# Moving a chain of small VectorE operations from the attention heads into the MLP slots ahead of them

## The chip, the cores and the metric

The kernel runs on one core of a Trainium2 chip. The metric is the device time of one execution in microseconds (us), lower is better. The engines are named as in the profile: PE is TensorE, DVE is VectorE, ACT is ScalarE, POOL is GpSimd, and SP issues the DMAs.

## The reference, cut to what matters

An adaLN block: a modulated full attention, and then two layers of windowed attention with a gated MLP. The change lies in the two layers. Per layer, on 4 sequences of 1024 tokens with D = 256, 8 heads of 64:

```
h = shift_token(x); q, k, v = split(h @ wqkv)           # 8 heads each
q = q / |q| * q_scale ;  k = k / |k| * k_scale          # l2norm over 64
q, k = rotary_xpos(q, k)
o = softmax(8 * q @ k_window.T) @ v_window              # own and previous 128 tokens
x = x + o @ wo
h = layernorm(shift_token(x)) * lg + lb
a, g = split(h @ w1 + b1);  x = x + (a * gelu(g)) @ w2 + b2
```

The change concerns `1 / |q|` and `1 / |k|`, the inverse norms.

## The kernel before, in words

A unit is 128 tokens of one sequence in one layer: 64 units. Four units make a group (QUAD = 4), so there are 16 groups, 8 to a layer. Each engine's program is written out by hand as a list of calls in one fixed order, and an engine executes its list strictly in that order; semaphores make one engine wait for another.

A group has two phases. First come twelve rounds of heads, `for r in range(EARLY)`: round r takes one pair of heads of one unit through scores (PE, `scores`, L1178), the masked row minimum with the additions (DVE, `minima`, L1528), the exponentials with their sums (ACT, `exps`, L1337), the reciprocal of the sums (DVE, `inverse`, L1536), the product with it (POOL, `probabilities`, L1737), the transposition and the product with the values (PE). Then come sixteen slots, `for k in range(SLOTS)`. They hold the last four rounds, the MLP of the group in twelve pieces (PE `hidden`, ACT `gelu`, DVE `up_out` L1588, ACT `u_split`, DVE `u_split` L1594, PE `outputs`), and the projections of the next group's four units (PE `qkv`). With the projections goes the preparation of the next group's q and k: ACT squares them, DVE adds the squares up (`sums`, L1495, slots 3, 6, 11 and 13), POOL multiplies by the rotary tables (`trig`, L1725 twice and L1730 once, slots 4, 7, 12 and 14, each after the sums of its unit), and DVE makes the inverse norms from the sums (`norms`, L1501, with `rsqrt`, L89 to L94) and applies them (`rotated`, L1512 and L1514).

`norms(q)` serves two units. It is a chain of 12 DVE operations on 128x32 numbers, each of which waits for the one ahead of it: a maximum, a shift, a subtraction and three Newton steps of three operations. For a group's first two units the call stands in slot 8 of the group in front. For its last two units it stands behind the second round of heads (r = 1). What it makes is first used in `rotated`, called in rounds 3 and 5.

Four PSUM banks A0 to A3 serve both the heads' scores and the MLP's `hidden`. The scores of round 0 take A0 and A1 and can start when `up_out` of MLP piece 10 has read these; those of round 1 take A2 and A3 behind `up_out` of piece 11. PE's list at the start of the heads is scores of rounds 0 and 1, `outputs` of pieces 6 to 8, scores of rounds 2 and 3, `outputs` of pieces 9 to 11. Round 2 of the scores waits until `minima` of round 0 has read the bank. On DVE the slots end with the last `up_out` and `u_split` and one `y_out` (L1601), then the `minima` of the heads follow.

Of the kernel before, what the change touches and what calls it, by code (L numbers as in the profile page):

```python
# [85 lines left out]
def rsqrt(dve, link, y, v, a):  # L86


    link(dve.tensor_scalar(a.bitcast(U32), v.bitcast(U32), 1, None, ALU.logical_shift_right))  # L89
    link(dve.tensor_scalar(y.bitcast(I32), a.bitcast(I32), -1.0, float(MAGIC), ALU.mult, ALU.add))  # L90
    for _ in range(3):
        link(dve.scalar_tensor_tensor(out=a, in0=y, scalar=-0.5, in1=y, op0=ALU.mult, op1=ALU.mult))
        link(dve.tensor_tensor(a, a, v, ALU.mult))
        link(dve.scalar_tensor_tensor(out=y, in0=a, scalar=1.5, in1=y, op0=ALU.add, op1=ALU.mult))  # L94
# [895 lines left out]
def layers_block(nc, io, scratch, out, ident, cols):  # L990
# [3 lines left out]
    with ExitStack() as ctx:  # L994
# [130 lines left out]
        def head(first, r):  # L1125

            return first + r // PAIRS, r % PAIRS
# [355 lines left out]
        def _(eng):  # L1483
# [13 lines left out]
            def norms(q, also=None):  # L1497

                w.wait_ge(sq_used, 2 * q + 2)
                n = 4 * LH  # L1500
                link.done(eng.tensor_scalar(ss[:, q % 2, 0:n], ss[:, q % 2, 0:n], NORM_EPS ** 2, None, ALU.max))  # L1501
                if also is not None:
                    j = 2 * (also % 2)
                    link.done(eng.tensor_scalar(ss[:, q % 2, n:n + 2], mv[:, j:j + 2, 1], LN_EPS, None, ALU.add))
                    n += 2
                link.wait()
                rsqrt(eng, link, rn[:, q % 2, 0:n], ss[:, q % 2, 0:n], ra[:, 0:n])

            def rotated(n):
                w.wait_ge(trig_ready, 3 * n + 3)  # L1510
                a = t1[:, n % 2]
                eng.tensor_tensor(a, a, t2[:, n % 2], ALU.add).then_inc(t2_used, 1)  # L1512
                w.wait_ge(t2_used, n + 1)
                eng.tensor_tensor(a, a, rn[:, (n // 2) % 2, 2 * LH * (n % 2):2 * LH * (n % 2) + 2 * LH].unsqueeze(2).to_broadcast([P, 2 * LH, HD]),  # L1514
                                  ALU.mult).then_inc(rot_ready, 1)

            def minima(n, c):
                R = PAIRS * n + c
                filled(w, "s", R)
                w.wait_ge(par_loaded, 16 * 3)  # L1520
                w.wait_ge(w2_ready, 2)
                if R >= SS:
                    filled(w, "p_t", R - SS)
                own, prev = n % KS, (n - 1) % KS
                keep = mask[:, 0, 0:P] if windows(n) == 1 else mask[:, int(own > prev), :]
                for e in range(2):
                    ps = banks[f"A{2 * (R % 2) + e}"]
                    eng.tensor_tensor_reduce(sm[:, R % SS, e, 0:P * windows(n)], ps[:, 0:P * windows(n)], keep, 1.0, 3.0e38,  # L1528
                                             ALU.add, ALU.min, nb[:, R % SS, e:e + 1]).then_inc(sm_ready, 1)

            def inverse(n, c):
                R = PAIRS * n + c
                w.wait_ge(ex_ready, 2 * R + 2)
                if R >= SS:
                    w.wait_ge(pn_ready, R - SS + 1)
                eng.reciprocal(rinv[:, R % SS, :], rsum[:, R % SS, :]).then_inc(ri_ready, 1)  # L1536

            def o_split(n):
                w.wait_ge(ohi_ready, n + 1)
                eng.tensor_tensor(o_lo[:, n % 2].rearrange("p c n -> p (c n)"), banks["O"][:, :],  # L1540
                                  o_hi[:, n % 2].rearrange("p c n -> p (c n)").bitcast(F32), ALU.subtract).then_inc(o_ready, 1)
# [55 lines left out]
            def y_out(q):  # L1597
                ps = filled(w, "y", q)
                w.wait_ge(xb_ready, 2 * q + 2)
                y = yb[:, 2 * (q % 2):2 * (q % 2) + 2, :].rearrange("p a d -> p (a d)")  # L1600
                eng.tensor_tensor(y, ps[:, :], y, ALU.add).then_inc(y_ready, 1)  # L1601
# [21 lines left out]
            for g in range(-1, GROUPS + 1):  # L1623
                first, following, m0 = QUAD * g, QUAD * (g + 1), HC * g
                ahead = following < UNITS
                if g == GROUPS:
                    y_out(2 * g - 1)
                    break
                if g >= 0:
                    for r in range(EARLY):  # L1630
                        if r == 8:
                            o_split(first)
                        if r == 4 and g >= 1:
                            y_out(2 * g - 1)
                        if r >= 2 and r % 2 == 0:
                            inverse(*head(first, r - 2)), inverse(*head(first, r - 1))
                        minima(*head(first, r))
                        if r == 1:
                            norms(first // 2 + 1)
                        if r in (3, 5):  # L1640
                            rotated(first + 2 + (r - 3) // 2)
                        if r == 9:
                            residual(first)
                        if r == 11 and ahead:
                            h_split(following)
                        if g == GL:
                            for i in W_1.get(r - 1, ()):
                                piece_1(i)
                for k in range(SLOTS):
                    r = EARLY + 2 * k  # L1650
                    if k in (5, 8) and ahead:
                        h_split(following + 2 + (k - 5) // 3)
                    if g >= 0:
                        if k < 3:
                            inverse(*head(first, r - 2)), inverse(*head(first, r - 1))
                        if k in (0, 2, 4):
                            o_split(first + 1 + k // 2)
                        if k < 2:
                            minima(*head(first, r)), minima(*head(first, r + 1))
                        if k == 0:  # L1660
                            residual(first + 1)
                            moments(first)
                        if k == 1:
                            if ahead:
                                h_split(following + 1)
                            moments(first + 1)
                            deviation(first // 2)
                        if k == 2:
                            layer_norm(first // 2, rs)
                        if k == 3:  # L1670
                            f_split(first), f_split(first + 1)
                        if k == 4:
                            residual(first + 2)
                    if k >= 5 and g >= 0:
                        up_out(m0 + k - 5)
                    if k >= 6 and g >= 0:
                        u_split(m0 + k - 6)
                    if g >= 0:
                        if k == 5:
                            moments(first + 2)  # L1680
                        if k == 6:
                            residual(first + 3)
                        if k == 8:
                            moments(first + 3)
                            if not ahead:
                                deviation(first // 2 + 1)
                                layer_norm(first // 2 + 1, rs)
                    if k == 8 and ahead:
                        norms(following // 2, also=first // 2 + 1 if g >= 0 else None)
                        if g >= 0:  # L1690
                            layer_norm(first // 2 + 1, rn[:, (following // 2) % 2, 4 * LH:4 * LH + 2])
                    if k == 9 and g >= 0:
                        f_split(first + 2), f_split(first + 3)
                    if k in (3, 6, 11, 13) and ahead:
                        sums(following + k // 3 - 1)
                    if k in (9, 10) and ahead:
                        rotated(following + k - 9)
                    if g == -1 and k == 7:
                        first_w1()
                if g >= 0:  # L1700
                    up_out(m0 + HC - 1)
                    u_split(m0 + HC - 2), u_split(m0 + HC - 1)
                    y_out(2 * g)
# [332 lines left out]
```

## Time and profile before

| | |
|---|---|
| median of 3 runs (lowest to highest) | 2208.16 us (2204.4 to 2209.06) |
| the profiled execution, its span | 2207.61 us, 2205.8 us |
| mean granted TensorE clock | 0.944 |
| busy share of the span: PE, DVE, ACT, POOL | 85%, 68%, 54%, 45% |
| where the two layers begin | the first scores at 720.69 us |

The shares are averages over a first part (modulated attention) and the two layers. What a change at the boundary of two groups does is read from the stretch around such a boundary, where one group's slots end and the next group's heads begin: which engine waits there, and for what.

### The profile page before, as it was taken

What the parts mean: (1) busy time and instruction counts of PE and PEld (TensorE: products, weight loads), DVE (VectorE), ACT (ScalarE), POOL (GpSimd) and SP (SyncE); (2) the same over time, 40 slices, a digit from 0 to 9 for tenths busy, and PEclk for the clock granted to TensorE, in tenths of its full rate; (3) what the DMA queues carried; (4) which work ended last, traced back from release to release, by engine and by line L of the source; (5) the groups of instructions that cost most, each with busy time, mean ns of one, the idle gap of its engine ahead of it and who ended that gap; (6) DMA issues with size and microseconds to landing.
All of it is one profiled execution on the core that took longest, in us unless ns stands there. A gap on an engine that the chain in (4) does not pass through costs nothing.

```text
span 2205.8 us, 36469 instructions
## 1 busy us (share of the span) xinstructions
PE 1865.4 (85%) x12941; PEld 1403.2 (64%) x12941; DVE 1510.0 (68%) x3723; ACT 1186.2 (54%) x2717; POOL 996.6 (45%) x788
## 2 busy tenths in 40 slices
PE   5569999999954799888899888987888999888986
PEld 3444444444433587776777867766776777777776
DVE  3678878877653685766867758584776857768673
ACT  0545545443433656656566565664656566565562
POOL 0325544647463444444444435543545445454451
PEclk7779999999976999999999999998999999999998
DMA  4000010101024000000000002011000000000000
GB/s 141 24 26 27 1 34 11 41 16 51 15 67 134 11 20 17 19 12 24 20 17 21 10 26 68 17 53 32 25 16 29 27 26 25 18 30 26 26 18 22
DMA packets 83407, 68.58 MB, mean 31 GB/s; under 512 B 10853, under 2 KB 79509, under 8 KB 83225
## 3 DMA queue, kind: packets, MB, share of 16 engines
q1 hardware_dynamic: 83224, 66.25, 9.7%
q8 instruction: 103, 1.69, 0.3%
q14 instruction: 80, 0.65, 0.1%
HBM read 45.22 MB, written 16.81 MB: 28 GB/s over the span
## 4 chain that ended last, share of the span: by engine, by line
PE 35%; DVE 18%; issue 6%; ACT 5%; DMA 2%; SPq 1%; POOL 1%; DVEq 0%; ACTq 0%; POOLq 0%
PE bank_O L1201 4%; PE bank_T L1189 3%; PE bank_A L260 3%; PE bank_A L262 3%; PE bank_P L260 3%; PE bank_A L261 3%; ACT l_sm L1337 3%; PE bank_P L261 2%; PE bank_P L262 2%; DVE l_t L1512 2%; PE bank_A L1178 2%; DVE l_sm L1528 2%; DVE l_u_lo L1594 2%; PE bank_T L1168 2%; PE bank_T L260 1%
## 5 line engine op out<-in xcount | busy, mean ns | idle before, releaser
L1737 POOL TENSOR_TENSOR l_sm<-l_sm,l_rinv 128x512 f32<-128x512 f32 (+1 forms) x256 | 250.1, 998 | 366.1 <-DVE l_rinv L1536 365.8
L1725 POOL TENSOR_TENSOR l_t<-l_qk,l_tab 128x512 f32<-128x512 f32 x128 | 170.1, 1350 | 328.8 <-DVE l_ss L1495 328.8
L1337 ACT ACTIVATE l_sm<-l_sm,l_nb 128x256 f32<-128x256 f32 (+1 forms) x512 | 248.1, 486 | 82.0 <-DVE l_nb L1528 81.8
L260 PE MATMUL bank_A<-l_f_hi,l_w_hi 128*114 128x256 f32 (+1 forms) x768 | 220.1, 287 | 3.7 <-DVE l_f_lo L1573 2.7
L262 PE MATMUL bank_A<-l_f_hi,l_w_lo 128*114 128x256 f32 (+1 forms) x768 | 216.0, 281 | 0.0
L261 PE MATMUL bank_A<-l_f_lo,l_w_hi 128*114 128x256 f32 (+1 forms) x768 | 215.8, 281 | 0.0
L1528 DVE CUSTOM_DVE_ANT_0 l_sm<-bank_A,l_mask 128x256 f32<-128x256 f32 (+1 forms) x512 | 177.1, 401 | 52.0 <-PE bank_A L1178 51.5
L1189 PE MATMUL bank_T<-ident,l_sm 128*128 128x128 f32 x960 | 149.1, 290 | 65.7 <-POOL l_sm L1737 34.4
L618 ACT ACTIVATE pr<-ps_S 128x1024 f32<-128x1024 f32 x128 | 130.7, 1023 | 125.4 <-PE ps_S L512 124.6
L1594 DVE TENSOR_TENSOR l_u_lo<-l_up,l_u_hi 114x256 fp32r<-114x256 f32 (+1 forms) x192 | 197.8, 1036 | 0.1
L861 POOL TENSOR_TENSOR acc<-acc,pr 128x1024 f32<-128x1024 f32 x64 | 155.8, 2435 | 51.0 <-ACT pr L618 46.5
L733 DVE TENSOR_REDUCE mxr<-ps_M 128x2 f32<-128x1024 f32 x128 | 154.8, 1210 | 32.3 <-PE ps_M L523 31.5
L1201 PE MATMUL bank_O<-l_pt,l_vt 128*64 128x128 f32 x1920 | 142.8, 288 | 35.9 <-DVE l_o_lo L1540 30.4
L1189 PEld LDWEIGHTS bank_T<-ident,l_sm 128*128 128x128 f32 x960 | 105.7, 145 | 101.1 <-issue 53.7
L1346 ACT COPY l_pt<-bank_T 128x512 f32<-128x512 f32 (+1 forms) x256 | 132.1, 560 | 65.3 <-PE bank_T L1189 65.3
L260 PE MATMUL bank_P<-l_wqkv_hi,l_h_hi 128*128 128x512 f32 x366 | 155.0, 423 | 9.6 <-DVE l_h_lo L1490 9.6
L1730 POOL TENSOR_TENSOR l_t<-l_qk,l_tab 128x1024 f32<-128x1024 f32 x64 | 157.0, 2453 | 0.0
L1201 PEld LDWEIGHTS bank_O<-l_pt,l_vt 128*64 128x64 f32 x1920 | 111.1, 139 | 64.5 <-DVE l_o_lo L1540 37.4
L1373 ACT ACTIVATE l_ge<-bank_A,cols 114x256 f32<-114x256 f32 (+1 forms) x192 | 90.9, 474 | 109.5 <-PE bank_A L262 102.8
L1178 PE MATMUL bank_A<-l_kt,l_qt 64*128 64x256 f32 (+1 forms) x1024 | 146.8, 403 | 1.5 <-DVE l_nb L1528 1.3
L1309 ACT COPY l_qk<-bank_P 128x512 f32<-128x512 f32 x122 | 71.6, 587 | 139.5 <-PE bank_P L262 139.5
L261 PE MATMUL bank_P<-l_wqkv_lo,l_h_hi 128*128 128x512 f32 x366 | 145.7, 398 | 0.0
(268 smaller groups left out, 5127.3 us busy)
## 6 DMA issues: line engine op xcount, KB each, us to landing
l_xs<-x_layers SPq DMA_DIRECT2D x64, 128.0 KB, 2.5
x<-in_x SPq DMA_DIRECT2D x8, 512.0 KB, 3.9
base_rows<-x SPq DMA_DIRECT2D x16, 256.0 KB, 2.1
x_layers<-x SPq DMA_DIRECT2D x16, 256.0 KB, 2.1
l_xs<-x_layers SPq DMA_DIRECT2D x64, 64.0 KB, 2.2
x_layers<-l_yb SPq DMA_DIRECT2D x32, 128.0 KB, 1.8
l_base<-base_rows SPq DMA_DIRECT2D x32, 128.0 KB, 3.1
out<-l_yb SPq DMA_DIRECT2D x32, 128.0 KB, 1.7
```

The source lines that it names most:

```text
L260: pe.matmul(out, a_hi, b_hi, start=(start and k == 0), stop=False)
L261: pe.matmul(out, a_hi, b_lo, start=False, stop=False)
L262: last = pe.matmul(out, a_lo, b_hi, start=False, stop=(stop and k == n - 1))
L1178: last = eng.matmul(halves[e][:, 0:P * windows(n)], qt[rows, n % QUAD, c, :], kt[rows, key_slots(n), c, :], start=True, stop=True)
L1189: last = eng.transpose(ps[:, q:q + P], sm[:, R % SS, e, P * v:P * v + P], ident[:, :])
L1201: last = eng.matmul(banks["O"][HD * e:HD * e + HD, P * c:P * c + P], vt[:, s, q:q + HD], pt[:, R % 2, 2 * e + v, :], start=(v == 0), stop= ...
L1337: eng.activation(row, row, ACT.Exp, bias=nb[:, R % SS, e:e + 1], scale=-1.0, accum_out=rsum[:, R % SS, e:e + 1]).then_inc(ex_ready, 1)
L1528: eng.tensor_tensor_reduce(sm[:, R % SS, e, 0:P * windows(n)], ps[:, 0:P * windows(n)], keep, 1.0, 3.0e38, ALU.add, ALU.min, nb[:, R % SS, ...
L1594: eng.tensor_tensor(u_lo[0:CS[j], m % US, :], up[0:CS[j], m % 3, :], u_hi[0:CS[j], m % US, :].bitcast(F32), ALU.subtract).then_inc(u_ready, 1)
L1725: eng.tensor_tensor(dst[:, :, :, lo:lo + H2], src[:, :, :, hi:hi + H2], table[:, :, 1, lo:lo + H2].unsqueeze(2).to_broadcast([P, 2, LH, H2 ...
L1730: eng.tensor_tensor(t1[:, n % 2].rearrange("p (a h) d -> p a h d", a=2), src, table[:, :, 0, :].unsqueeze(2).to_broadcast([P, 2, LH, HD]), ...
L1737: eng.tensor_tensor(row, row, rinv[:, R % SS, :].unsqueeze(2).to_broadcast([P, 2, P * windows(n)]), ALU.mult).then_inc(pn_ready, 1)
```

## The change

The call of `norms` for a group's last two units is taken out of the heads (behind the `minima` of round 1) and put at the end of slot 14 of the group in front, behind that slot's `up_out` and `u_split`. Only DVE's list changes; those of PE, ACT, POOL and SP are the same, and no instruction is added or dropped.

```diff
                         minima(*head(first, r))
-                        if r == 1:
-                            norms(first // 2 + 1)
                         if r in (3, 5):
                             rotated(first + 2 + (r - 3) // 2)
...
                     if k in (9, 10) and ahead:
                         rotated(following + k - 9)
+                    if k == 14 and ahead:
+                        norms(following // 2 + 1)
                     if g == -1 and k == 7:
                         first_w1()
```

The first place is DVE's list at the end of the slots in front of group 4 (`l_up` is `up_out`, `l_u_lo` is `u_split`, `l_yb` is `y_out`, and `l_sm,l_nb<-bank_A` is the first of the `minima`). Before:

```order
L1588 SCALAR_TENSOR_TENSOR l_up<-bank_A,cols,l_ge 114x256
L1594 TENSOR_TENSOR l_u_lo<-l_up,l_u_hi 114x256
L1588 SCALAR_TENSOR_TENSOR l_up<-bank_A,cols,l_ge 113x256
L1594 TENSOR_TENSOR l_u_lo<-l_up,l_u_hi 114x256
L1588 SCALAR_TENSOR_TENSOR l_up<-bank_A,cols,l_ge 113x256
L1594 TENSOR_TENSOR l_u_lo<-l_up,l_u_hi 113x256 x2
L1601 TENSOR_TENSOR l_yb<-bank_O,l_yb 128x512
L1528 ISA l_sm,l_nb<-bank_A,l_mask 128x128
```

After, with the middle of the chain left out:

```order
L1588 SCALAR_TENSOR_TENSOR l_up<-bank_A,cols,l_ge 114x256
L1594 TENSOR_TENSOR l_u_lo<-l_up,l_u_hi 114x256
L1501 TENSOR_SCALAR l_ss<-l_ss 128x32
L89 TENSOR_SCALAR l_ra<-l_ss 128x32
...
L94 SCALAR_TENSOR_TENSOR l_rn<-l_ra,l_rn 128x32
L1588 SCALAR_TENSOR_TENSOR l_up<-bank_A,cols,l_ge 113x256
L1594 TENSOR_TENSOR l_u_lo<-l_up,l_u_hi 114x256
L1588 SCALAR_TENSOR_TENSOR l_up<-bank_A,cols,l_ge 113x256
L1594 TENSOR_TENSOR l_u_lo<-l_up,l_u_hi 113x256 x2
L1601 TENSOR_TENSOR l_yb<-bank_O,l_yb 128x512
L1528 ISA l_sm,l_nb<-bank_A,l_mask 128x128
```

The twelve operations from L1501 to the last L94 now stand ahead of `up_out` of pieces 10 and 11 (the two L1588 with 113 rows), of the three last `u_split`, of `y_out` and of the heads' first `minima`.

The second place is DVE's list behind the first two rounds of `minima` of the same group. Before:

```order
L1528 ISA l_sm,l_nb<-bank_A,l_mask 128x128
L1528 ISA l_nb 128x1
L1501 TENSOR_SCALAR l_ss<-l_ss 128x32
L89 TENSOR_SCALAR l_ra<-l_ss 128x32
...
L94 SCALAR_TENSOR_TENSOR l_rn<-l_ra,l_rn 128x32
L1536 RECIPROCAL l_rinv<-l_rsum 128x2 x2
L1528 ISA l_sm,l_nb<-bank_A,l_mask 128x128
```

After:

```order
L1528 ISA l_sm,l_nb<-bank_A,l_mask 128x128
L1528 ISA l_nb 128x1
L1536 RECIPROCAL l_rinv<-l_rsum 128x2 x2
L1528 ISA l_sm,l_nb<-bank_A,l_mask 128x128
L1528 ISA l_nb 128x1
```

Where the chain stood between the `minima` of round 1 and the two reciprocals of rounds 0 and 1 (L1536), the reciprocals now follow the `minima` directly.

This happens at the boundary in front of each of the groups 1 to 15. In front of group 0 there is no MLP in the slots: there the chain moves from behind the first two `minima` to ahead of them, directly behind the last `sums`.

## Rows read from the trace of the kernel before

**Rows 1.** The chain that ended last, start and length of each step.

```profile
1087.13 0.60 DVE l_yb L1601
...
1088.57 0.11 DVE l_ss L1501
```

**Rows 2.** Instructions of DVE in time order, group 3 into group 4.

```profile
1072.96 0.42 DVE L1594 TENSOR_TENSOR l_u_lo<-l_up,l_u_hi 113x256 fp32r<-113x256 f32 x1
1073.29 1.21 DVE L1495 TENSOR_REDUCE l_ss<-l_t 128x16 f32<-128x1024 f32 x1
...
1081.44 1.40 DVE L1594 TENSOR_TENSOR l_u_lo<-l_up,l_u_hi 114x256 fp32r<-114x256 f32 x1
1082.76 0.47 DVE L1588 SCALAR_TENSOR_TENSOR l_up<-bank_A,cols,l_ge 113x256 f32<-113x256 f32 x1
1083.15 1.11 DVE L1594 TENSOR_TENSOR l_u_lo<-l_up,l_u_hi 114x256 fp32r<-114x256 f32 x1
...
1084.93 2.20 DVE L1594 TENSOR_TENSOR l_u_lo<-l_up,l_u_hi 113x256 fp32r<-113x256 f32 x2
1087.05 0.68 DVE L1601 TENSOR_TENSOR l_yb<-bank_O,l_yb 128x512 f32<-128x512 f32 x1
1087.65 0.28 DVE L1528 CUSTOM_DVE_ANT_0 l_sm<-bank_A,l_mask 128x128 f32<-128x128 f32 x1
...
1088.91 0.18 DVE L90 TENSOR_SCALAR l_rn<-l_ra 128x32 int32<-128x32 int32 x1
...
1091.18 0.24 DVE L1536 RECIPROCAL l_rinv<-l_rsum 128x2 f32<-128x2 f32 x2
1091.39 0.29 DVE L1528 CUSTOM_DVE_ANT_0 l_sm<-bank_A,l_mask 128x128 f32<-128x128 f32 x1
```

**Rows 3.** Instructions of POOL in the same stretch.

```profile
1081.27 2.71 POOL L1725 TENSOR_TENSOR l_t<-l_qk,l_tab 128x512 f32<-128x512 f32 x2 [1.55 <-DVE l_ss L1495]
1083.94 2.57 POOL L1730 TENSOR_TENSOR l_t<-l_qk,l_tab 128x1024 f32<-128x1024 f32 x1
```

**Rows 4.** Instructions of ACT in the same stretch.

```profile
1088.02 1.28 ACT L1337 ACT_TABLE_LOAD   x1 [2.56 <-DVE l_nb L1528]
...
1090.78 0.19 ACT L1337 ACTIVATION_READ_ACCUMULATOR l_sm<-l_sm,l_nb 128x1 f32 x1
```

**Rows 5.** Instructions of PE in the same stretch.

```profile
1085.14 0.71 PE L1178 MATMUL bank_A<-l_kt,l_qt 64*128 64x128 f32 x8
...
1092.18 0.41 PE L1189 MATMUL bank_T<-ident,l_sm 128*128 128x128 f32 x2 [0.74 <-POOL l_sm L1737]
```

**Rows 6.** Instructions of DVE at the start of group 0.

```profile
726.39 2.27 DVE L92 SCALAR_TENSOR_TENSOR l_ra<-l_rn 128x32 f32<-128x32 f32 x1
...
730.65 0.27 DVE L1528 CUSTOM_DVE_ANT_0 l_sm<-bank_A,l_mask 128x128 f32<-128x128 f32 x1
```

**Rows 7.** Instructions of DVE in layer 2, starts of groups 9 to 12.

```profile
1564.27 0.41 DVE L1528 CUSTOM_DVE_ANT_0 l_sm<-bank_A,l_mask 128x256 f32<-128x256 f32 x1
...
1656.54 0.28 DVE L1528 CUSTOM_DVE_ANT_0 l_sm<-bank_A,l_mask 128x128 f32<-128x128 f32 x1
...
1657.59 0.68 DVE L89 TENSOR_SCALAR l_ra<-l_ss 128x32 uint32<-128x32 uint32 x1
...
1661.69 0.29 DVE L1528 CUSTOM_DVE_ANT_0 l_sm<-bank_A,l_mask 128x128 f32<-128x128 f32 x1
...
1747.13 0.41 DVE L1528 CUSTOM_DVE_ANT_0 l_sm<-bank_A,l_mask 128x256 f32<-128x256 f32 x1
...
1839.42 0.28 DVE L1528 CUSTOM_DVE_ANT_0 l_sm<-bank_A,l_mask 128x128 f32<-128x128 f32 x1
```

**Rows 8.** A wait of PE that lasted 3.59 us.

```profile
1369.02 1.32 PE L1168 MATMUL bank_T<-ident,l_t 128*128 128x128 f32 x5 [3.59 <-ACT l_pt L1346]
```

**Rows 9.** Busy us of each engine and granted clock (PEclk) in two stretches.

```profile
1368.30:1378.40 10.10, 8.24 (x42) 6.10 (x43) 5.80 (x15) 5.86 (x17) 8.63 (x7) 0.50 0.63 190
...
1754.00:1757.00 3.00, 2.88 (x13) 2.00 (x13) 2.96 (x3) 2.13 (x8) 0.54 (x1) 0.50 0.05 14
```

## The prediction

> **What bounds the kernel now.** I read the chain of waits first, around one boundary of two groups, the one in front of group 4. There the chain runs for the end of the slots and the start of the heads on DVE: through `y_out` at 1087.13 us, through the heads' first `minima`, and then straight into the chain of norms at 1088.57 [rows 1]. Read alone, this says that the norms are on the path, and that some 2.7 us would go at each boundary if they moved away. Two more views are needed before that is believed: what DVE would do there without them, and what it does in the place where they are put.
>
> The first is the time order of ACT beside that of DVE. The first `minima` begin at 1087.65 [rows 2]. ACT then loads a table for the exponential, from 1088.02 on, and its exponentials of rounds 0 and 1 end at 1090.78 + 0.19 = 1090.97 [rows 4]. DVE's next work behind the norms, the reciprocals, needs those sums. It begins at 1091.18, and the next `minima` at 1091.39 [rows 2]. So the norms fill a hole in which DVE would have stood waiting for ACT until 1090.97.
>
> The second is the end of the slots, from 1081 to 1087, on DVE and POOL together. While POOL runs its three rotary products, two of them from 1081.27 and the third from 1083.94 to 1083.94 + 2.57 = 1086.51 [rows 3], the `u_split` on DVE take 1.40, 1.11 and 2.20 (for two), where one takes 0.42 at 1072.96, with POOL idle [rows 2]. Each ends shortly after a POOL instruction does. `up_out`, which reads a PSUM bank, is not held: 0.47 in the midst of it [rows 2]. A DVE operation on SBUF alone thus waits for the POOL instruction in progress. The norms are such operations: in front of group 0, with POOL in its rotary products, one of them took 2.27 [rows 6], about POOL's third product, against 0.18 in the heads of group 4 [rows 2]; one in layer 2 took 0.68 [rows 7].
>
> The Trainium skill says the same of this port ("SBUF — State Buffer", section "SBUF: two separate sides"): VectorE and GpSimd hold the shared pair in turn for a whole instruction, and the other blocks. By that rule the moved chain pays in full what is worked out below. By equal sharing of the port instead it would merely run slower, nearer to the second rival. The 2.27 of the rows speaks for the rule.
>
> **What goes in the heads.** Twelve operations leave the hole. In layer 1 the two reciprocals can then run as soon as ACT is done, at 1090.97 instead of 1091.18: the next `minima` come 0.2 us nearer to the first ones, 3.53 behind them instead of 3.74. I take 0.2 for the eight boundaries in front of groups 1 to 8; groups with wider scores wait longer for ACT, so not more. In layer 2 POOL has its last products of `finish` at that place and holds the chain up: from the first to the third `minima` it takes 1661.69 - 1656.54 = 5.15 [rows 7]. Without the chain this should be 3.53 again, a gain of 1.62 at each of the seven boundaries in front of groups 9 to 15.
>
> **What comes in the slots.** Now the chain starts behind the `u_split` that ends near 1082.8. Its first operation waits for POOL's second product, its second for the third product, which ends at 1086.51. Only two of twelve are hidden under POOL. Behind that end follow: the second operation, 0.21; the other ten, 1091.18 - 1088.91 = 2.27 [rows 2]; `up_out` twice, 0.39 each (1082.76 to 1083.15); `u_split` three times, 0.33 each (1072.96 to 1073.29); `y_out`, 0.60 (1087.05 to 1087.65). The sum is 0.21 + 2.27 + 0.78 + 0.99 + 0.60 = 4.85. Before, only 1087.65 - 1086.51 = 1.14 lay behind POOL's end, because DVE had used POOL's time for two `up_out` and a `u_split`. So the heads' first `minima` come 4.85 - 1.14 = 3.71 us later.
>
> Queued behind the chain on DVE are the `up_out` of pieces 10 and 11, and for these PE waits: the scores of rounds 0 and 1 need the banks that they read. Before, the scores began at 1085.14 [rows 5], with PE busy up to them. Now the chain ends at 1086.51 + 0.21 + 2.27 = 1088.99, `up_out` of piece 10 at 1089.46, and PE stands for 1089.46 - 1085.14 = 4.3 us. The `outputs` of pieces 6 to 11 are ready, but stand behind the scores in PE's list. So the other engines don't run ahead: PE, ACT and POOL start the heads as late as DVE does, and nothing gives the 3.71 back.
>
> **PE's clock.** The trace of before has no such PE wait at these boundaries. The nearest is one of 3.59 us [rows 8], behind which the granted clock was at 1.2 GHz for some 10 us, 0.50 over 10.10 us [rows 9]. If the clock drops here, it does so at the start of the heads. What that costs: in layer 2 a stretch at 0.50 lies some 7 us behind the first `minima` of group 11, from 1754.00 on [rows 9], and from group 11 to 12 it took 1839.42 - 1747.13 = 92.29, from 9 to 10 1656.54 - 1564.27 = 92.27 [rows 7]: nothing lost. This is the lower end, 0. The upper end: 10.1 us at half speed lose 5.05 of PE's work, of which the wait of 0.74 ahead of the first transposition [rows 5] gives back a part: 4.3. I take 0.5, near to the row of the same place, since what is late at the start of the heads is DVE.
>
> **Group 0.** POOL's products end there at 726.39 + 2.27 = 728.66 [rows 6], and four operations of the chain are held until then, wherever it starts; the other eight take 8 x 0.227 = 1.8, to 730.5. Before, `minima` and exponentials of two rounds ran beside it, and the third `minima` came at 730.65 [rows 6]. Now they come behind it: 3.53 less the table load of 1.28 [rows 4] = 2.25, to 732.7. That is 2.1 lost.
>
> **The sum.** Layer 1: 8 x (3.71 - 0.2) = 28.1. Layer 2: 7 x (3.71 - 1.62) = 14.6. Group 0: 2.1. Clock: 15 x 0.5 = 7.5. Together 52.3. The profiled execution took 2207.61, 1.8 more than its span and 0.55 less than the median of the runs: 2207.6 + 52.3 = 2260.
>
> **Rivals.** The first is PE's clock as the bound: at each of the 15 boundaries the full 4.3 instead of 0.5, 15 x 3.8 = 57 more, 2317. For it speaks the long stretch behind the 3.59 us [rows 8, 9]; against it the stretch in group 11 that cost nothing. The Trainium skill ("TensorE: Matmul & The Clock Gate", section "HAM oscillation — how this bites in real kernels") has PE throttled again in every round of a loop whose idle gaps are long; by that rule the low clock would come at each boundary. No stretch of before shows it at these places.
>
> The second ends on the other side: the norms are not held by POOL, for they are short. The chain then takes its 12 x 0.227 = 2.72 from 1082.76, ends at 1085.48, and uses time in which DVE stood before. `up_out` is done at 1085.87, one `u_split` still waits for POOL's end and is done at 1086.84, and 0.39 + 0.33 + 0.33 + 0.60 follow: 1088.49, only 0.84 later. Layer 1 would lose 8 x 0.64 = 5.1, layer 2 gain 7 x 0.78 = 5.5, group 0 gain 1.8, since the chain would be done when POOL is (728.66 instead of 730.5): 2.2 faster in all, 2205. It decides as soon as the shift is under the 0.2 to 1.62 that the heads get back. The 2.27 and 0.68 speak against it.
>
> A third, that the norms really are on the path in the heads, as rows 1 show, and their 2.7 us come back: it would need the exponentials done by 1088.5, and they end at 1090.97.
>
> **How the numbers follow.** The forecast has a chance of 0.77; its own range is 2245 to 2280 (the clock between 0 and 1.5 a boundary, and the shift 0.4 off either way). PE's clock 0.12, the second rival 0.08, the third 0.01, none of these 0.02. The range that should hold the time 8 times in 10 is 2236 to 2300: it takes in most of the forecast and the nearer part of the clock's case. Within 0.2%, 4.4 us, a measurement of this kernel can't tell a change from none: the second rival lies mostly there. Faster 0.03, same 0.06, slower 0.91.
>
> **What would show it.** In the profile of the changed kernel, in front of group 4: the first operation of the chain held for about 1.2 us and the second for about 2.4, all others near 0.2; the first `minima` some 4.85 us behind the end of POOL's third product instead of 1.14; a wait of PE of about 4.3 us ahead of the first scores, released by `up_out`; 3.53 from the first to the third `minima` in both layers; and the distance from one group's first `minima` to the next group's larger by 3.5 to 4 us in layer 1 and by some 2 to 2.6 in layer 2. It is wrong if the chain's operations all take 0.2, if PE doesn't wait there, or if the boundary shifts but the groups' distance doesn't grow. A granted clock of 0.50 over the whole first half of the heads, with PE busy throughout, would be the first rival.

## The result, and the profile after

The changed kernel takes 2255.94 us, the median of 4 runs (2252.85 to 2261.47); the kernel before takes 2208.61 beside it (4 runs, 2204.4 to 2210.19). The ratio is 1.022, with a 95% interval of 1.0193 to 1.0247: 47 us slower. The profiled execution took 2253.29, its span is 2251.5, and its mean granted clock 0.930 instead of 0.944. The prediction was 2260, slower.

The chain that ended last, in front of group 4 (start, length, engine, line), answers to [rows 1]:

```profile
1091.62 1.32 DVE l_u_lo L1594
1092.94 1.20 DVE l_ss L1501
...
1094.16 2.30 DVE l_ra L89
...
1098.73 0.50 DVE l_up L1588
...
1099.37 1.52 PE bank_A L1178 x8
```

The norms still stand in it, but now ahead of `up_out`, and behind `up_out` the chain goes on to PE. Before, it went on to the heads on DVE.

DVE in time order, same place, as [rows 2]:

```profile
1091.55 1.40 DVE L1594 TENSOR_TENSOR l_u_lo<-l_up,l_u_hi 114x256 fp32r<-114x256 f32 x1
1092.87 1.26 DVE L1501 TENSOR_SCALAR l_ss<-l_ss 128x32 f32<-128x32 f32 x1
1094.16 2.29 DVE L89 TENSOR_SCALAR l_ra<-l_ss 128x32 uint32<-128x32 uint32 x1
1096.48 0.18 DVE L90 TENSOR_SCALAR l_rn<-l_ra 128x32 int32<-128x32 int32 x1
...
1098.73 0.48 DVE L1588 SCALAR_TENSOR_TENSOR l_up<-bank_A,cols,l_ge 113x256 f32<-113x256 f32 x1
1099.13 0.42 DVE L1594 TENSOR_TENSOR l_u_lo<-l_up,l_u_hi 114x256 fp32r<-114x256 f32 x1
...
1099.86 0.98 DVE L1594 TENSOR_TENSOR l_u_lo<-l_up,l_u_hi 113x256 fp32r<-113x256 f32 x2
...
1101.36 0.28 DVE L1528 CUSTOM_DVE_ANT_0 l_sm<-bank_A,l_mask 128x128 f32<-128x128 f32 x1
...
1103.93 0.17 DVE L1536 RECIPROCAL l_rinv<-l_rsum 128x2 f32<-128x2 f32 x1 [1.65 <-ACT l_sm L1337]
1104.70 0.17 DVE L1536 RECIPROCAL l_rinv<-l_rsum 128x2 f32<-128x2 f32 x1 [0.60 <-ACT l_sm L1337]
1105.77 0.29 DVE L1528 CUSTOM_DVE_ANT_0 l_sm<-bank_A,l_mask 128x128 f32<-128x128 f32 x1 [0.90 <-PE bank_A L1178]
```

POOL there, as [rows 3]:

```profile
1091.37 2.71 POOL L1725 TENSOR_TENSOR l_t<-l_qk,l_tab 128x512 f32<-128x512 f32 x2 [1.55 <-DVE l_ss L1495]
1094.05 2.36 POOL L1730 TENSOR_TENSOR l_t<-l_qk,l_tab 128x1024 f32<-128x1024 f32 x1
```

The first two operations of the chain end when a POOL product ends: 1092.87 + 1.26 = 1094.13 beside 1091.37 + 2.71 = 1094.08, and 1094.16 + 2.29 = 1096.45 beside 1094.05 + 2.36 = 1096.41. The rest takes its usual 0.2 each. The first `minima` come 1101.36 - 1096.41 = 4.95 behind POOL's end; before, 1.14. The three `u_split` that POOL had held (1.11, and 2.20 for two, [rows 2]) now take 0.42 and 0.98: POOL's hold went over to the norms, and the work that it had covered is done behind it.

PE, as [rows 5], and the waits of PE grouped (us in total, times, longest):

```profile
1099.37 1.52 PE L1178 MATMUL bank_A<-l_kt,l_qt 64*128 64x128 f32 x8 [4.06 <-DVE l_up L1588]
...
1104.95 0.99 PE L1178 MATMUL bank_A<-l_kt,l_qt 64*128 64x128 f32 x8
```

```profile
PE bank_A L1178 <- DVE l_up L1588: 61.2, 15, 4.4
```

PE stands 4.06 to 4.4 us for `up_out` at all 15 boundaries. What its clock does, in three stretches around the boundary (length, busy us of PE, its weight loads, DVE, ACT and POOL, granted clock, DMA share, GB/s), as [rows 9]:

```profile
1092.00:1098.70 6.70, 3.31 (x28) 3.10 (x27) 6.33 (x13) 1.03 (x3) 4.41 (x3) 1.00 0.00 0
1098.80:1105.50 6.70, 6.13 (x30) 5.53 (x32) 3.68 (x16) 3.74 (x11) 1.16 (x2) 0.50 0.22 69
1105.60:1112.00 6.40, 5.91 (x53) 4.84 (x52) 6.19 (x22) 4.04 (x16) 1.19 (x2) 1.00 0.13 44
```

The granted clock falls to 1.2 GHz just ahead of the end of the wait (the scores start at 1099.37), stays there for the 6.7 us of the second stretch, and is at 2.4 again behind it. Such a fall, of 6.8 us and once of 3.4, stands at each of the 15 boundaries.

Group 0 and the starts of groups 9 and 10 on DVE, as [rows 6, 7]:

```profile
725.01 2.27 DVE L92 SCALAR_TENSOR_TENSOR l_ra<-l_rn 128x32 f32<-128x32 f32 x1
...
731.23 0.27 DVE L1528 CUSTOM_DVE_ANT_0 l_sm<-bank_A,l_mask 128x128 f32<-128x128 f32 x1
...
1598.56 0.42 DVE L1528 CUSTOM_DVE_ANT_0 l_sm<-bank_A,l_mask 128x256 f32<-128x256 f32 x1
...
1602.59 0.43 DVE L1528 CUSTOM_DVE_ANT_0 l_sm<-bank_A,l_mask 128x256 f32<-128x256 f32 x1
...
1692.77 0.28 DVE L1528 CUSTOM_DVE_ANT_0 l_sm<-bank_A,l_mask 128x128 f32<-128x128 f32 x1
```

From the first to the third `minima` of group 9 it takes 1602.59 - 1598.56 = 4.03 (5.36 before), and from group 9's first to group 10's 1692.77 - 1598.56 = 94.21, instead of 92.27 [rows 7].

### The profile page after: what moved, and what is told of

The parts are those of the page before. It is cut to its first block, busy times and chain, and to the rows that moved or that the text cites. A ratio compares the mean times of both kernels' runs of the same rounds, so it can differ in the third digit from the quotient of the medians.

```text
span 2251.5 us, 36484 instructions
## 1 busy us (share of the span) xinstructions
PE 1885.6 (84%) x12941; PEld 1429.1 (63%) x12941; DVE 1515.1 (67%) x3723; ACT 1189.5 (53%) x2717; POOL 993.0 (44%) x788
## 4 chain that ended last, share of the span: by engine, by line
PE 35%; DVE 19%; ACT 6%; issue 5%; DMA 2%; SPq 1%; POOL 1%; DVEq 0%; ACTq 0%; POOLq 0%
PE bank_A L1178 4%; PE bank_O L1201 4%; PE bank_T L1189 3%; PE bank_P L260 3%; ACT l_sm L1337 3%; PE bank_P L261 2%; PE bank_P L262 2%; DVE l_u_lo L1594 2%; PE bank_A L260 2%; PE bank_A L262 2%; PE bank_A L261 2%; DVE l_t L1512 2%; DVE l_ra L89 2%; PE bank_T L1168 2%; PE bank_T L260 1%
## 5 line engine op out<-in xcount | busy, mean ns | idle before, releaser
L1178 PE MATMUL bank_A<-l_kt,l_qt 64*128 64x256 f32 (+1 forms) x1024 | 155.8, 425 | 71.3 <-DVE l_up L1588 61.2
L1189 PE MATMUL bank_T<-ident,l_sm 128*128 128x128 f32 x960 | 144.4, 287 | 31.2 <-DVE l_h_lo L1490 20.7
L1594 DVE TENSOR_TENSOR l_u_lo<-l_up,l_u_hi 114x256 fp32r<-114x256 f32 (+1 forms) x192 | 166.9, 869 | 2.2
L1178 PEld LDWEIGHTS bank_A<-l_kt,l_qt 64*128 64x128 f32 x1024 | 96.1, 207 | 101.4 <-issue 85.1
```

What stands on the lines that cost most here:

```text
L1178: last = eng.matmul(halves[e][:, 0:P * windows(n)], qt[rows, n % QUAD, c, :], kt[rows, key_slots(n), c, :], start=True, stop=True)
L1189: last = eng.transpose(ps[:, q:q + P], sm[:, R % SS, e, P * v:P * v + P], ident[:, :])
L1594: eng.tensor_tensor(u_lo[0:CS[j], m % US, :], up[0:CS[j], m % 3, :], u_hi[0:CS[j], m % US, :].bitcast(F32), ALU.subtract).then_inc(u_ready, 1)
```

## The experiments

Ratios are to the kernel before, run beside them. "First to third `minima`" is the length of the heads' start; it depends on whether the scores of round 0 are 128 wide (even groups) or 256 (odd groups).

**What the chain costs in its old place.** The kernel before, with the call taken out from group 1 on:

```diff
-                        if r == 1:
+                        if r == 1 and g <= 0:
                             norms(first // 2 + 1)
```

> The kernel before, without the chain of norms of the last two units from group 1 on (those units use group 0's inverse norms). It asks what the chain cost at its old place. My theory: there it filled a hole in which DVE would wait for ACT's exponentials, so little is gained: 0.2 us at each of 8 boundaries in layer 1, 1.3 to 1.6 at each of 7 in layer 2 (where POOL held the chain), about 12 in all: 2197 us, 2192 to 2201. In the trace the third minima follow the first by 3.5 (128-wide scores) or 4.1 (256-wide). Rival, the chain was on the path as the chain of waits shows it: 2.7 us gone at each of 15 boundaries and more in layer 2, 40 to 48 in all: 2160 to 2168.

Measured: 2193.77 us, ratio 0.9942 (0.9927 to 0.9957): 13 us, not 40. DVE, in front of group 4:

```profile
1086.21 0.27 DVE L1528 CUSTOM_DVE_ANT_0 l_sm<-bank_A,l_mask 128x128 f32<-128x128 f32 x1
...
1088.78 0.17 DVE L1536 RECIPROCAL l_rinv<-l_rsum 128x2 f32<-128x2 f32 x1 [1.65 <-ACT l_sm L1337]
1089.55 0.17 DVE L1536 RECIPROCAL l_rinv<-l_rsum 128x2 f32<-128x2 f32 x1 [0.60 <-ACT l_sm L1337]
1089.67 0.29 DVE L1528 CUSTOM_DVE_ANT_0 l_sm<-bank_A,l_mask 128x128 f32<-128x128 f32 x1
```

Without the chain DVE waits 1.65 and 0.60 for ACT. From the first to the third `minima` it takes 3.46 instead of 3.74 [rows 2]. The chain filled a hole; 13 us is what emptying this place is worth.

**Is it POOL that makes the new place dear?** The last unit's rotary products are cut to one head of 16, in both kernels (the rest of these products is left out):

```diff
+                nh = 1 if n % QUAD == 3 and n > 3 else LH
+                na = 1 if nh == 1 else 2
...
-                    eng.tensor_tensor(dst[:, :, :, lo:lo + H2], src[:, :, :, hi:hi + H2],
+                    eng.tensor_tensor(dst[:, 0:na, 0:nh, lo:lo + H2], src[:, 0:na, 0:nh, hi:hi + H2],
...
```

> The kernel before, with POOL's rotary products of every group's last unit (from group 1 on) cut to one of sixteen heads; the rest of that unit keeps older numbers. With its partner, the same cut in the changed kernel, it asks whether POOL's products are what makes the slot a bad place. My theory: without them the last three u_split aren't held, the first minima come some 1.4 us earlier at each of 15 boundaries: about 2187 us, 2180 to 2195. Rival, that POOL's products hold nothing: 2208, within 3.

> The changed kernel with the same cut of POOL's last rotary products to one of sixteen heads. My theory: all twelve operations of the chain take about 0.2 us, the chain ends before PE asks for its scores, PE's wait of 4.06 us is gone, and the change costs next to nothing against its partner without POOL's products: 2180 to 2200, within 10 of the partner. Rivals: that the chain costs what it does because it stands ahead of the last up_out, POOL or not: then some 35 to 47 us more than the partner, 2222 to 2234; that the loss is DVE's own 2.7 us a boundary: 25 to 35 more than the partner.

Measured: 2191.25 (ratio 0.993, 0.9912 to 0.9948) with the chain in its old place, 2187.55 (0.9915, 0.9898 to 0.9931) in the new. DVE and then PE of the second one, in front of group 4:

```profile
1082.96 0.23 DVE L1501 TENSOR_SCALAR l_ss<-l_ss 128x32 f32<-128x32 f32 x1
1083.22 0.25 DVE L89 TENSOR_SCALAR l_ra<-l_ss 128x32 uint32<-128x32 uint32 x1
...
1088.39 0.28 DVE L1528 CUSTOM_DVE_ANT_0 l_sm<-bank_A,l_mask 128x128 f32<-128x128 f32 x1
```

```profile
1086.39 0.49 PE L1178 MATMUL bank_A<-l_kt,l_qt 64*128 64x128 f32 x4
1087.12 0.49 PE L1178 MATMUL bank_A<-l_kt,l_qt 64*128 64x128 f32 x4 [0.23 <-DVE l_up L1588]
```

With short products on POOL the same move costs nothing (its median is 3.7 us below its partner's, and the two intervals overlap), the chain is not held, and PE waits 0.23. So the 47 us hang on POOL's products; that the chain stands ahead of `up_out` is not enough.

**What does PE's clock cost?** In the changed kernel PE makes 20 transpositions that nobody reads, ahead of the first scores:

```diff
+                if g >= 0 and ahead:
+                    ps = banks[f"T{psum.turn % 2}"]
+                    w.wait_ge(kt_ready, following + 2)
+                    for i in range(20):
+                        eng.transpose(ps[:, P * (i % 4):P * (i % 4) + P], ident[:, :], ident[:, :])
```

> The changed kernel with 20 transpositions of the identity, whose result nobody reads, in front of PE's first scores of every group but the first, so that PE works through most of its wait of 4.06 us. It asks what part of the loss is PE's clock. My theory: the clock stays at 2.4 GHz there, the third minima follow the first by 3.5 (128-wide) or 4.1 (256-wide) instead of 4.0 to 4.5, and 0.3 to 0.9 us come back at each boundary, about 8 in all: 2248 us, 2243 to 2252; the shift of the first minima stays. Rival, the low clock is most of the loss: 2225 or less. Rival, the clock costs nothing, since the heads have slack: 2256, within 3.

Measured: 2251.72, ratio 1.0205 (1.0187 to 1.0222): 4 us less than the changed kernel, half of what was expected. These medians were not taken side by side, and the two intervals overlap. In the traces it takes 5.7 us less from the first `minima` of group 1 to the end; what lies ahead of these scatters from run to run. PE, and one stretch of this kernel (its lines stand 5 lower):

```profile
1101.01 2.35 PE L1297 MATMUL bank_T<-ident 128*128 128x128 f32 x20
1105.24 0.49 PE L1178 MATMUL bank_A<-l_kt,l_qt 64*128 64x128 f32 x4 [1.88 <-DVE l_up L1593]
```

```profile
1104.80:1111.00 6.20, 5.53 (x35) 4.83 (x36) 3.81 (x19) 3.74 (x11) 0.79 (x2) 0.72 0.24 74
```

The wait is 1.88 instead of 4.06. The clock still falls here, later and for 3.4 us. From first to third `minima` it takes 3.46 to 3.54 and 4.02 at most boundaries (4.41 and 4.3 in the changed kernel), 0.2 to 1.0 less; where the clock fell earlier and for 6.8 us, in groups 1 and 14, it takes 5.30 and 4.44.

At 8 of the 15 boundaries the clock falls, at the other 7 it doesn't. One of the 7 is the one in front of group 12. The stretch from there to group 13, and the first `minima` of both groups:

```profile
1878.00:1974.00 96.00, 83.76 (x649) 70.75 (x650) 67.23 (x195) 54.77 (x144) 43.17 (x40) 1.00 0.08 24
```

```profile
1881.68 0.28 DVE L1533 CUSTOM_DVE_ANT_0 l_sm<-bank_A,l_mask 128x128 f32<-128x128 f32 x1
...
1973.96 0.41 DVE L1533 CUSTOM_DVE_ANT_0 l_sm<-bank_A,l_mask 128x256 f32<-128x256 f32 x1
```

The distance of the two groups is 92.28 with the clock at 2.4 GHz throughout, 93.10 in the changed kernel, 90.58 before: 1.70 of the 2.52 lost stay. Behind all seven boundaries the stretch to the next group's first `minima` (or to the end) is 0.6 shorter on average than in the changed kernel (from 0.5 longer to 2.5 shorter). So the low clock is worth 4 to 8 us of the 47 (15 times 0.6 is 8, an estimate), and that it is most of the loss is out.

**Behind the last `up_out` instead of ahead of two of them.** In the changed kernel:

```diff
-                    if k == 14 and ahead:
-                        norms(following // 2 + 1)
...
                     up_out(m0 + HC - 1)
+                if ahead:
+                    norms(following // 2 + 1)
+                if g >= 0:
                     u_split(m0 + HC - 2), u_split(m0 + HC - 1)
```

> The chain neither in the heads nor in slot 14, but right behind the last up_out of the slots: PE's scores no longer wait for it, POOL's third product still holds its first operation. My theory: PE doesn't wait and its clock stays at 2.4 GHz, but DVE still pays the chain behind POOL's end: the first minima come 2.8 us later than in the kernel before, less 0.2 in layer 1 and 1.6 in layer 2 that the heads get back, plus 2 for group 0: about 31 in all, 2240 us, 2234 to 2246. Rival, what costs in the change is PE's wait behind up_out and its clock: then about 2210, 2204 to 2216.

Measured: 2235.6, ratio 1.0115 (1.0091 to 1.0139). DVE and PE, in front of group 4:

```profile
1095.04 1.60 DVE L1501 TENSOR_SCALAR l_ss<-l_ss 128x32 f32<-128x32 f32 x1
1096.68 0.18 DVE L89 TENSOR_SCALAR l_ra<-l_ss 128x32 uint32<-128x32 uint32 x1
...
1100.42 0.28 DVE L1528 CUSTOM_DVE_ANT_0 l_sm<-bank_A,l_mask 128x128 f32<-128x128 f32 x1
```

```profile
1095.24 0.72 PE L1178 MATMUL bank_A<-l_kt,l_qt 64*128 64x128 f32 x8
...
1100.98 0.91 PE L1178 MATMUL bank_A<-l_kt,l_qt 64*128 64x128 f32 x8 [2.70 <-DVE l_nb L1528]
```

PE no longer waits for `up_out`, and 20 of the 47 us are gone. The other 27 stay: POOL still holds one operation (1.60), the other eleven follow its end, and the first `minima` come 2.7 later behind the start of POOL's third product than before. PE was not expected to wait, nor its clock to fall. But PE's wait comes one step later, for the `minima` (2.70), and the clock falls at 13 of the 15 boundaries. That costs little here: the heads' start takes 3.46 and 4.02, as without the chain, and from group 1 to 2, with 6.8 us at 1.2 GHz, it takes 93.09, from 3 to 4, without a fall, 93.07. So the place in front of `up_out` costs 20 us, what the clock takes included, and the chain's operations on DVE behind POOL's end cost 27.

**POOL's last products behind `y_out`.** The chain in the new place of layer 1, and the products held back until the slots' last `y_out` (`0 <= g < GL` are the boundaries in front of groups 1 to 8):

```diff
-                        if r == 1:
+                        if r == 1 and (g == 0 or g > GL):
                             norms(first // 2 + 1)
...
+                    if k == 14 and ahead and 0 <= g < GL:
+                        norms(following // 2 + 1)
...
+                    if k == 14 and ahead and 0 <= g < GL:
+                        w.wait_ge(y_ready, 2 * g + 1)
```

> In front of groups 1 to 8 the chain stands in slot 14 as in the change, but POOL's rotary products of the last unit wait until y_out is done, so that they run at the start of the heads; elsewhere the kernel before. My theory: the chain's twelve operations take 0.2 each, none of the last u_split is held, the first minima come about 0.7 us earlier than before and the third 0.2 nearer to them; POOL's products end near the time at which it is wanted for the first probabilities, some 0 to 0.7 late. 0 to 0.9 us gained at each of 8 boundaries: 2203 us, 2199 to 2210. Rival, POOL's products, 5.2 us long, delay the first probabilities and with them the group: 1 to 2 us lost at each: 2216 to 2226.

Measured: 2218.73, ratio 1.0041 (1.0024 to 1.0059), the other side of what I had expected, and in the rival's range. The chain is free (0.17 to 0.20 each), the heads' start takes 3.46 and 4.02. But POOL, and then PE, in group 4 (first `minima` at 1092.54; POOL's lines stand 2 lower):

```profile
1095.18 2.39 POOL L1732 TENSOR_TENSOR l_t<-l_qk,l_tab 128x1024 f32<-128x1024 f32 x1
1097.53 3.14 POOL L1739 TENSOR_TENSOR l_sm<-l_sm,l_rinv 128x256 f32<-128x256 f32 x2
```

```profile
1099.27 0.41 PE L1189 MATMUL bank_T<-ident,l_sm 128*128 128x128 f32 x2 [2.22 <-POOL l_sm L1739]
1100.82 0.66 PE L1189 MATMUL bank_T<-ident,l_sm 128*128 128x128 f32 x2 [1.14 <-POOL l_sm L1739]
```

The products now stand ahead of the first `probabilities`, and PE waits 2.22 and 1.14 for these, where it waited 0.74 [rows 5]. Only a part of that is the queue on POOL: the first two `probabilities` took 3.14 instead of 1.19, for now `rotated` runs on DVE beside them, at 1.79 and 1.52 instead of its usual 1.2. There POOL's operations are held beside DVE's, as DVE's were beside POOL's.

**The other stream: `finish` on POOL in layer 2.** `finish` multiplies what the MLP gave by the gate and adds the base, two POOL operations for each unit (called its products here). In layer 2 those for a group's first two units are called at the end of its slots, run at the start of the next heads, and hold the chain in its old place [rows 7]; those for its last two units stand in round 6 of the next heads. One kernel moves the first pair into round 6 and the second into round 8, one joins that with the step above (SP's loads and stores of these units move along, left out):

```diff
                         if r == 6 and g >= 1:
+                            finish(first - 4), finish(first - 3)
+                        if r == 8 and g >= 1:
                             finish(first - 2), finish(first - 1)
...
-                if g >= 0:
-                    finish(first), finish(first + 1)
```

> The kernel before, with the chain at its old place, and POOL's last products of a group (gate and base, layer 2 only) moved from the end of the slots into the next group's rounds 6 and 8. It asks whether the hole in the heads holds the chain alone for nothing. My theory: the chain isn't held in layer 2 either, the third minima follow the first by 3.7 (128-wide) and 4.3 (256-wide) as in layer 1 instead of 5.15 and 5.36, and 1.1 to 1.4 us are gained at each of 7 boundaries, 8.6 in all: 2199 us, 2194 to 2204. Rival, the products hold other DVE operations in rounds 6 and 8, or POOL's probabilities there come late: nothing gained, 2208, within 4.

> products_behind_y and finish_later in one. If the two are independent, their gains add: about 2194 us, 2188 to 2203, and it is the fastest of all that compute the reference. Rival, either one loses: between 2203 and 2220.

Measured: 2209.21, ratio 1.0005 (0.999 to 1.002), and 2218.55, 1.0045 (1.0029 to 1.0061). Both miss, and lie where the rivals had them. The chain was free, and the heads' start shrank from 5.36 to 4.27 and from 5.15 to 3.74. But from group 9 to 10 it took 94.51 instead of 92.27, from 10 to 11 89.63 instead of 90.59. POOL and PE in group 9 of the first:

```profile
1584.25 0.73 POOL L1755 TENSOR_TENSOR l_yb<-l_yb,l_base 128x256 f32<-128x256 f32 x1 [1.32 <-DMA l_base<-base_rows]
...
1586.43 2.04 POOL L1737 TENSOR_TENSOR l_sm<-l_sm,l_rinv 128x512 f32<-128x512 f32 x2
```

```profile
1587.52 0.66 PE L1189 MATMUL bank_T<-ident,l_sm 128*128 128x128 f32 x4 [1.25 <-POOL l_sm L1737]
```

The second pair waits for its load, `probabilities` stand behind it, and PE waits for these.

**`finish` of the last two units in the slots.** The first pair goes into round 6 of the next heads, the second into slot 2 behind these heads; the chain keeps its old place, and SP's list moves along as above:

```diff
                         if r == 6 and g >= 1:
-                            finish(first - 2), finish(first - 1)
+                            finish(first - 4), finish(first - 3)
...
+                    if k == 2 and g >= 1:
+                        finish(first - 2), finish(first - 1)
...
-                if g >= 0:
-                    finish(first), finish(first + 1)
```

> As finish_later, the chain at its old place, but the second pair of POOL's last products goes to slot 2 behind the last probabilities, where POOL stands for 5 us before its next work, and only the first pair to round 6, where POOL did two such pairs' worth of work before only once. Theory: in finish_later the hole was freed (third minima 3.74 and 4.27 behind the first) and 2 us were given back by late probabilities in rounds 6 to 8 of every second group; with the second pair in POOL's idle time that loss goes, 1.1 to 1.4 us at each of 7 boundaries stay, less up to 0.7 by which the layer norm on DVE is held: 2203 us, 2198 to 2207. Rival, POOL's work is on the path wherever it is put in the heads or slots: 2208 or more.

Measured: 2201.46, ratio 0.9962 (0.9948 to 0.9975), below both kernels. DVE at the start of group 10:

```profile
1655.80 0.28 DVE L1528 CUSTOM_DVE_ANT_0 l_sm<-bank_A,l_mask 128x128 f32<-128x128 f32 x1
...
1656.85 0.18 DVE L89 TENSOR_SCALAR l_ra<-l_ss 128x32 uint32<-128x32 uint32 x1
...
1659.54 0.29 DVE L1528 CUSTOM_DVE_ANT_0 l_sm<-bank_A,l_mask 128x128 f32<-128x128 f32 x1
```

The operation that took 0.68 [rows 7] takes 0.18, the heads' start 3.74 instead of 5.15, and this time five of the six distances between groups 9 and 15 are shorter, by 1.05 to 1.38 (the sixth is 0.5 longer).

## Why the prediction was right

By its own account, against the profiled executions (the parts add up to the difference of the spans; the first `minima` of groups 1, 9 and 15 came at 815.87, 1564.27 and 2112.85 before, at 819.59, 1598.56 and 2160.57 after):

| stretch | predicted | measured |
|---|---|---|
| start to group 1's first `minima` | 2.1 + 3.71 = 5.8 | 819.59 - 815.87 = 3.7 |
| groups 1 to 9, eight distances | 8 x 4.01 = 32.1 | 778.97 - 748.40 = 30.6 |
| groups 9 to 15, six distances | 6 x 2.59 = 15.5 | 562.01 - 548.58 = 13.4 |
| group 15's first `minima` to the end | 0.5 - 1.62 = -1.1 | 90.93 - 92.95 = -2.0 |
| sum | 52.3 | 45.7 |

- **Held by POOL:** right. 1.26 and 2.29 (about 1.2 and 2.4 predicted), the other ten 0.18 to 0.19, at all 15 boundaries. That POOL decides is shown by the pair with short products, where nothing is left of the 47 us. The Trainium skill ("SBUF — State Buffer", section "SBUF: two separate sides") lets one of the two engines hold the port for a whole instruction; the trace agrees, with each held operation ending within 0.05 us of a POOL instruction. The prediction's sentence that a DVE operation on SBUF alone waits is too wide, though: a reciprocal of 128x2 at 1022.56 in the kernel before took its usual 0.17 in the midst of a POOL product (1.04 from 1022.14 on).
- **The shift of the first `minima`:** 3.71 predicted, 4.95 instead of 4.85 behind POOL's third product. Counted from that product's start it is (1101.36 - 1094.05) - (1087.65 - 1083.94) = 3.60, for the product became shorter, 2.36 instead of 2.57. That nothing gives it back was wrong in the small: 0.2 to 0.8 come back later in the heads, in all groups but one. From group 9 to 10 the shift of 3.6 and the 1.3 that the start gives back make 2.3, and the distance grew by 1.94. It is not the clock that comes back: with the 20 transpositions, from group 12 to 13 and with no fall, 3.6 less 1.7 make 1.9, and it grew by 1.70.
- **PE's wait:** 4.3 predicted, 4.06 to 4.4. Of the `outputs` that the prediction calls ready only those of pieces 6 to 8 were: the `u_split` of pieces 9 to 11 stand behind the chain too. That changes nothing here, since all of them stand behind the scores.
- **What the heads give back:** the prediction asked for 3.53 from the first to the third `minima`. That failed: 4.41 in group 4, and 4.0 to 4.5 elsewhere (5.1 in group 7). ACT was done as worked out, the last reciprocal at 1104.70, but the third round's `minima` then waited 0.90 for PE's scores at the low clock. With the 20 transpositions it took 3.46 to 3.54 in six of the seven even groups. In odd ones 4.02 remains, where I had used the 3.53 of the even; as they came from 4.27 in layer 1, their gain of 0.25 is near the 0.2 all the same, but in layer 2 they come from 5.36 and gain 1.34 instead of 1.62.
- **The clock:** 0.5 a boundary was put in with no word on where it would show. It shows in this wait, 0.2 to 1.0 at most boundaries, and the seven boundaries without a fall put it at 0.6 on average. The first rival, 4.3 a boundary, is out. The Trainium skill ("TensorE: Matmul & The Clock Gate", section "HAM oscillation — how this bites in real kernels") has the throttle come back in every round, and it did, at all 15 boundaries. The first rival's price did not come with the low clock: in the low stretch in front of group 4 DVE waited 1.65 and 0.60 for ACT, and 0.90 for PE.
- **Group 0:** 2.1 predicted. The third `minima` come 731.23 - (725.01 + 2.27) = 3.95 behind the end of the last held operation, before 730.65 - (726.39 + 2.27) = 1.99 [rows 6]: 2.0 lost. What the whole start lost can't be read from 3.7: in three of the kernels above that change nothing ahead of group 0, its first `minima` came at 719.23, 722.51 and 725.24.
- **The other rivals:** norms that POOL doesn't hold would have taken 0.2 each, and two took 1.26 and 2.29. The norms on the path in the heads: at most 13 us, by leaving them out.

The median lies 4 us below the forecast and inside the range of 2245 to 2280. The 6.6 us between the sums are 2.1 at the start (within its scatter), 1.5 in layer 1, and 3.0 in layer 2, where the heads gave back more than was worked out. That layer 1 came out so near is in part luck: the start of the heads took longer than the prediction asked for, and what comes back later, which it left out, went the other way.

## What to carry to other kernels

A chain of waits that runs through an instruction doesn't say that its removal saves its length: look at what the engine does next, and when that could start at the earliest. Here 2.7 us at 15 places were worth 13 us, not 40. Before a chain of short DVE operations is moved, lay POOL's instructions beside the new place: each of them can cost the chain one operation's turn, and whatever stands behind the chain on DVE, and whoever waits for that, pays for the rest. Better moved is the POOL stream itself, to a place where neither the short operations nor POOL's next urgent product stands behind it; two of three such moves only changed who waited.

## What the runs showed of the hardware

- A 128x32 operation of 0.18 us took up to 2.29 us beside a POOL product, and one of the chain went through at each end of a POOL instruction. `up_out`, which reads a PSUM bank, took 0.47 in the midst of it [rows 2], a reciprocal of 128x2 its 0.17.
- POOL is held too: two `probabilities` took 3.14 instead of 1.19 beside `rotated` on DVE.
- POOL's third product took 2.36 instead of 2.57 in front of groups 1 to 15 of the changed kernel, where an operation of the chain stood behind it almost from its start to its end. Why was not tested.
- Behind PE's waits of 4.06 to 4.4 us for `up_out` the granted clock fell to 1.2 GHz at all 15 boundaries, behind those of 2.5 to 2.7 us for the `minima` at 13, behind those of 1.88 (once 2.21), with 20 transpositions ahead of them, at 8.
